# Attention on one core: SyncE issues the two rows of maxima ahead of the fills, and one latent load in each of three steps

## The chip, the cores and the metric

The kernel runs on one core of one Trainium2 chip. The metric is device time in microseconds (us). Three timed runs of the kernel before took 691.86, 695.33 and 696.31 us; their median is 695.33 us.

## What is computed

One transformer block on 8 batches of 512 tokens with 128 channels. The tokens are normalised; to them are added a causal attention with 16 heads of width 8, whose queries, keys and values are lifted to a latent width of 32 with a rotary embedding, and a mixture of 7 experts of which each token takes one, with a shared expert beside it. Cut to the attention that the change touches:

```python
q_lat = q @ q2l_w.T + q2l_b
k_lat = k @ kv2l_w.T + kv2l_b
q_lat = q_lat * cos + rotate_half(q_lat) * sin      # k_lat alike
q_for_k = q_lat @ wqk_w.T + wqk_b
att = einsum('bhql,bhkl->bhqk', q_for_k, k_lat) * L ** (-0.5)
att = softmax(where(causal, att, -inf), axis=-1)
y_lat = einsum('bhqk,bhkl->bhql', att, v_lat)
```

## The kernel before, in words

The program has three stages: a prologue (normalisation, projections, the shared expert, routing), the attention, and the experts. The change lies in the attention stage alone.

The attention handles 64 steps; a step is one head for a pair of batches, and four steps that follow each other are a group (G), whose latent queries and keys are made together. The loop runs `for n in range(FIRST, LAST)` on every engine, each with its own order of instructions, held together by semaphores. In iteration n:

- TensorE computes scores S of step n+2 (L1205), transposed scores ST of step n (L1220), the transpose of the maxima of step n+1 (L1228), the products of the probabilities with V of step n-1 (L1173), and a share of the next group's projections (L1189, L1251). It goes through four slots; in slot 0 comes the first pair of S and of ST, and so on.
- VectorE takes the row maxima of S (L1319), and makes the low half of the transposed maxima (L1326), after which `mxT_copied` is raised.
- ScalarE computes the exponentials of ST (L1108, eight in an iteration, of which TensorE's ST i+2 waits for number i), the high half of the maxima (L1115), and copies a group's keys into `dkq` (L1094).
- GpSimd masks the diagonal (L1080) and makes parts of `dkq`.
- SyncE moves data by DMA, all on one queue, and waits in order for what each needs:
  - three **fills** a step: 256 KB each from `dkq` into one of the five slots of `KQ` (L1000), for step n+4. TensorE reads the slot from S of that step on, that is two iterations later.
  - two rows of **maxima** a step: 4 KB in all, from `mxT` into two more rows of the same slot (L1006), for step n+1. The first ST of step n+1 cannot begin before they have landed (`mx_in`), since the maxima are subtracted inside that product.
  - three **latent loads** a group: 256 KB each from DRAM into `stk` (L983), for group G+1, and, twice in sixteen steps, a 512 KB transfer of `xres` (L1013, L1019).

A `part` from 0 to 3 says where in a group an iteration stands: n = -7 has part 0, so the iterations n = 0, 4, 8 and so on have part 3.

`dkq` has two halves, one for even and one for odd groups. The half that a group's keys go into was read by the fills of two groups earlier, so ScalarE's copy waits for them, in part 3 and with the exponentials of that iteration before and behind it:

```python
                if G >= 2 and f == 0:
                    for m in range(HG * (G - 2), HG * (G - 1)):
                        act.wait_ge(filled[m % SLOTS], 48 * (m // SLOTS + 1))
                nc.scalar.copy(dkq[:, KH, G % 2, half], tk1[:, half]).then_inc(kh_ready, 1)
```

In iteration n of part 3 these are the fills of steps n to n+3; those of step n+3 are issued in iteration n-1. There are 14 such copies, at n = 0, 4, ..., 52.

Of the kernel before, what the change touches and what calls it, by code (L numbers as in the profile page):

```python
# [6 lines left out]
F32 = mybir.dt.float32  # L7
# [12 lines left out]
L = 32  # L20
# [8 lines left out]
PT = 2 * T  # L29
QT = T // P  # L30
STEPS = PAIRS * H
GROUPS = STEPS // HG
SLOTS = 5
SBANKS = 3
KROWS = 3 * L
# [867 lines left out]
def attention(nc, d, bank, sem, sb, early, late, wout, wl2, v_all, stk, dkq, w13, w13_in, mixed_out, latent, out):  # L903

    KQ = sb("KQ", [P, 2, SLOTS, PT], F32R)
# [11 lines left out]
    mxT = sb("mxT", [2 * QT, 2, 2, P], F32R)  # L917
# [13 lines left out]
    stk_in = [sem(f"stk_in{i}") for i in range(2)]  # L931
# [4 lines left out]
    mx_in = [sem(f"mx_in{i}") for i in range(2)]  # L936
    s_ready, s_max = sem("s_ready"), sem("s_max")
    mxT_ready, mxT_high, mxT_copied = sem("mxT_ready"), sem("mxT_high"), sem("mxT_copied")
# [5 lines left out]
    def chunk(n):  # L944

        k = n - FIRST
        return 1 + k // HG, k % HG

    def live(G):

        return 1 <= G < GROUPS
# [22 lines left out]
    with nc.Block() as block:  # L974
        @block.sync
        def _(sp):
            def load_latents(G):

                pair, g = G // G_PER_PAIR, G % G_PER_PAIR
                if G >= 3:  # L980
                    sp.wait_ge(pa_ready, 8 * (G - 2))
                for r, hl in enumerate((0, 0, 1)):
                    sp.dma_start(stk[L * r:L * (r + 1), G % 2, :, :].bitcast(F32),  # L983
                                 latent[hl, :, L * g:L * (g + 1), PT * pair:PT * (pair + 1)].rearrange("k i n -> i k n")
                                 ).then_inc(stk_in[G % 2], 16)

            for n in range(FIRST, LAST):
                G, part = chunk(n)
                m = n + 4
                if 0 <= m < STEPS:  # L990
                    g, h, slot = m // HG, m % HG, m % SLOTS
                    if h == 0 and g:
                        sp.wait_ge(kl_ready, 2 * g)
                        sp.wait_ge(qh_ready, 2 * g)
                        sp.wait_ge(ql_ready, 2 * g)
                    if m >= SLOTS:
                        sp.wait_ge(st_ready, 8 * (m - SLOTS) + 8)
                    rows = slice(L * h, L * (h + 1))
                    for r, parts in enumerate((slice(KH, QH + 1, 2), slice(KH, QL + 1, 3), slice(KL, QH + 1))):
                        sp.dma_start(KQ[L * r:L * (r + 1), :, slot, :].bitcast(F32),  # L1000
                                     dkq[rows, parts, g % 2, :].bitcast(F32)).then_inc(filled[slot], 16)
                m = n + 1
                if 0 <= m < STEPS:
                    sp.wait_ge(mxT_copied, m + 1)
                    for hl in range(2):
                        sp.dma_start(KQ[KROWS + hl:KROWS + hl + 1, 1, m % SLOTS, :].bitcast(F32),  # L1006
                                     mxT[:, m % 2, hl, :].bitcast(F32)).then_inc(mx_in[m % 2], 16)
                if part == 0 and live(G + 1):
                    load_latents(G + 1)
                if n % H == 6 and 0 <= n - H < STEPS:  # L1010
                    pair = n // H - 1
                    sp.wait_ge(o_added, 2 * pair + 2)
                    sp.dma_start(out[PT * pair:PT * (pair + 1), :].rearrange("(t p) c -> p t c", p=P),  # L1013
                                 xres[:]).then_inc(mixed_out, 16)
                if n % H == 7 and 0 <= n < STEPS:
                    pair = n // H
                    if pair:
                        sp.wait_ge(mixed_out, 16 * pair)
                    sp.dma_start(xres[:], out[PT * pair:PT * (pair + 1), :].rearrange("(t p) c -> p t c", p=P)  # L1019
                                 ).then_inc(xres_in, 16)  # L1020

            for m in range(STEPS - HG, STEPS):
                sp.wait_ge(filled[m % SLOTS], 48 * (m // SLOTS + 1))
            sp.dma_start(w13, d["w13"]).then_inc(w13_in, 16)
            for half in range(2):
                sp.wait_ge(o_added, 2 * (PAIRS - 1) + half + 1)
                rows = slice(PT * (PAIRS - 1) + T * half, PT * (PAIRS - 1) + T * (half + 1))
                sp.dma_start(out[rows, :].rearrange("(t p) c -> p t c", p=P),
                             xres[:, QT * half:QT * (half + 1), :]).then_inc(mixed_out, 16)
# [576 lines left out]
```

## Time and profile before

| | |
|---|---|
| median of three runs | 695.33 us (691.86 to 696.31) |
| the profiled execution's own time | 692.87 us |
| its span, first to last instruction | 691.2 us |
| TensorE busy | 620.4 us, 90% of the span |
| VectorE busy | 488.0 us, 71% |
| ScalarE busy | 374.4 us, 54% |
| GpSimd busy | 379.3 us, 55% |
| mean granted TensorE clock | 0.95 |

The 64 attention steps run from about 156 to 573 us of the span, at some 6.4 us each. The profiled execution has 1.7 us outside its span. A busy share is an average over the stages, and ends of matmuls are modelled in the trace, so waits are read from the trace and not from the busy share.

### The profile page before, as it was taken

To read this page: it belongs to the slowest core of one execution; us is meant where nothing else is said; L and a number is where in the kernel's file an instruction comes from. 1 tells how busy PE (TensorE), PEld (TensorE's weight loads), DVE (VectorE), ACT (ScalarE), POOL (GpSimd) and SP (SyncE) were. 2 spreads that over 40 slices of the span, in tenths; PEclk is the share of its full clock that TensorE was granted. 3 is DMA by queue.
4 is the path that set the end of the run, shared out by engine and by line. 5 is a ranking of instruction groups with operands and counts; after the bars stand their busy time and mean duration, and the time that the engine had idled before them with its cause. 6 is when DMAs were issued, how large, how long until landed. Compare 5 with 4: busy or idle time off the path is not lost. (4 is left out here: it accounts for less than half of the span.)

```text
span 691.2 us, 13300 instructions
## 1 busy us (share of the span) xinstructions
PE 620.4 (90%) x3770; PEld 419.2 (61%) x3770; DVE 488.0 (71%) x1698; ACT 374.4 (54%) x912; POOL 379.3 (55%) x476
## 2 busy tenths in 40 slices
PE   5689999279999999999999999999999995799994
PEld 4568777136565565555555655555655543799993
DVE  5468664268888888888888888887876643566663
ACT  5773342126766766666666667576566564322220
POOL 8000768555665765665666556656554222266665
PEclk9789999558999999999999999999999998799998
DMA  8515964677688677597776677785558615633332
GB/s 271 184 61 182 280 206 134 140 156 154 133 181 186 129 174 163 116 201 173 150 166 139 143 167 183 161 170 122 110 116 193 124 39 201 179 32 28 31 32 24
DMA packets 58118, 99.06 MB, mean 143 GB/s; under 512 B 7072, under 2 KB 36640, under 8 KB 57792
## 3 DMA queue, kind: packets, MB, share of 16 engines
q1 hardware_dynamic: 50384, 89.61, 55.3%
q0 software_dynamic: 7376, 7.55, 6.1%
q10 hardware_dynamic: 288, 1.05, 0.5%
q8 instruction: 33, 0.54, 0.3%
q14 instruction: 37, 0.30, 0.1%
HBM read 27.47 MB, written 19.87 MB: 68 GB/s over the span
## 5 line engine op out<-in xcount | busy, mean ns | idle before, releaser
L1108 ACT ACTIVATE prob<-bank 128x512 f32<-128x512 f32 (+3 forms) x512 | 210.6, 435 | 132.7 <-PE bank L1220 132.4
L1319 DVE CUSTOM_DVE_ANT_0 scratch<-bank,late 128x512 bf16<-128x512 f32 (+3 forms) x512 | 228.5, 489 | 53.8 <-PE bank L1205 47.4
L1080 POOL TENSOR_SCALAR_AFFINE_SELECT prob<-prob 128x256 f32<-128x256 f32 x256 | 104.5, 408 | 176.0 <-ACT prob L1108 174.3
L1205 PE MATMUL bank<-KQ 96*128 96x256 f32 (+2 forms) x512 | 164.4, 396 | 2.3 <-DVE mx L1319 1.2
L1205 PEld LDWEIGHTS bank<-KQ 96*128 96x128 f32 x512 | 86.0, 193 | 104.3 <-issue 62.1
L1220 PE MATMUL bank<-KQ 98*128 98x256 f32 (+2 forms) x512 | 138.8, 345 | 5.0 <-DMA KQ<-mxT 3.2
L1173 PE MATMUL bank<-prob,v_all 128*18 128x256 f32 (+3 forms) x1024 | 105.5, 439 | 0.4 <-POOL prob L1080 0.2
L1220 PEld LDWEIGHTS bank<-KQ 98*128 98x128 f32 x512 | 88.2, 190 | 23.7 <-DMA KQ<-mxT 6.6
L1412 POOL DMA_INDIRECT out<-ye,token x38 | 59.2, 1557 | 37.4 <-DVE ye L1531 22.3
L1189 PE MATMUL bank<-stk,wl 96*128 96x512 f32 x120 | 53.2, 443 | 14.9 <-PEq L271 7.6
L341 POOL DMA_INDIRECT sorted_x<-xn,pos x32 | 32.6, 1019 | 52.3 <-DVEq L796 43.6
L1435 ACT ACTIVATE g<-bank 128x352 f32<-128x352 f32 x38 | 17.6, 464 | 62.3 <-PE bank L1445 62.3
L1302 DVE SCALAR_TENSOR_TENSOR tq<-bank,late 128x512 f32<-128x512 f32 x60 | 44.8, 747 | 5.0 <-PE bank L1189 5.0
L1302 DVE SCALAR_TENSOR_TENSOR tk<-bank,late 128x512 f32<-128x512 f32 x60 | 44.8, 747 | 4.7 <-PE bank L1189 4.7
L1319 DVE DVE_READ_ACCUMULATOR2_ANT mx<- 128x1 f32 x512 | 42.5, 83 | 0.0
L1046 POOL TENSOR_TENSOR tq<-tq 128x512 f32<-128x512 f32 x30 | 38.3, 1278 | 7.5 <-DVE tq L1302 7.3
L1518 DVE TENSOR_TENSOR gg<-g,bank 128x352 f32<-128x352 f32 x38 | 19.8, 521 | 31.6 <-ACT g L1435 31.6
L1173 PEld LDWEIGHTS bank<-prob,v_all 128*18 128x18 f32 x1024 | 17.4, 96 | 37.8 <-issue 22.4
L1059 POOL TENSOR_TENSOR dkq<-tq,dkq 128x512 fp32r<-128x512 f32 x30 | 38.8, 1292 | 2.7 <-ACT tq L1137 2.7
L1040 POOL TENSOR_TENSOR tk<-tk 128x512 f32<-128x512 f32 x30 | 38.3, 1278 | 1.9 <-DVE tk L1302 1.8
L1052 POOL TENSOR_TENSOR dkq<-tk,dkq 128x512 fp32r<-128x512 f32 x30 | 38.8, 1293 | 0.0
L1189 PEld LDWEIGHTS bank<-stk,wl 96*128 96x128 f32 x120 | 24.2, 201 | 21.5 <-issue 11.0
(170 smaller groups left out, 1003.8 us busy)
## 6 DMA issues: line engine op xcount, KB each, us to landing
KQ<-dkq SPq DMA_DIRECT2D x192, 256.0 KB, 4.3
stk<-latent SPq DMA_DIRECT2D x48, 256.0 KB, 4.3
latent<-qkH SPq DMA_DIRECT2D x8, 512.0 KB, 2.8
latent<-qkL SPq DMA_DIRECT2D x8, 512.0 KB, 4.1
x<-in_x SPq DMA_DIRECT2D x12, 256.0 KB, 4.8
sorted_x<-pad_sb POOLq DMA_DIRECT2D x10, 260.0 KB, 5.1
xs<-sorted_x SPq DMA_DIRECT2D x5, 520.0 KB, 8.8
dkq<-in_w SPq DMA_DIRECT2D x1, 2464.0 KB, 8.5
```

The costliest lines, as they stand in the source:

```text
L1040: nc.gpsimd.tensor_tensor(tk1[:, half], tk1[:, half], tk2[:, half], ALU.add).then_inc(k_added, 1)
L1052: nc.gpsimd.tensor_tensor(dkq[:, KL, G % 2, half], tk1[:, half], dkq[:, KH, G % 2, half].bitcast(F32), ALU.subtract).then_inc(kl_ready, 1)
L1059: nc.gpsimd.tensor_tensor(dkq[:, QL, G % 2, half], tq2[:, half], dkq[:, QH, G % 2, half].bitcast(F32), ALU.subtract).then_inc(ql_ready, 1)
L1080: nc.gpsimd.affine_select(out=diag, in_=diag, compare_op=ALU.is_ge, fill=0.0, base=0, pattern=[[0, 2], [1, P]], channel_multiplier=-1).the ...
L1108: nc.scalar.activation(prob[:, n % 2, cell, at:at + PW[j]], ST[i % 2][:, lo - q0:T - q0], ACT.Exp, scale=SCALE).then_inc(exp_done, 1)
L1173: last = nc.tensor.matmul(Y[L * q:L * q + YW, c0:T], vs[:, 2 * QT * pair + QT * b + j, at:at + YW], prob[:, m % 2, cell, at_p:at_p + PW[j] ...
L1189: nc.tensor.matmul(PA[:], wl2[:, kd, :], stk[:, G % 2, 1 - part // 2, T * f:T * (f + 1)], start=True, stop=True).then_inc(pa_ready, 1)
L1205: nc.tensor.matmul(S[k % SBANKS][:, 0:w], KQ[0:KROWS, 1, m % SLOTS, T * b + P * q:T * b + P * (q + 1)], KQ[0:KROWS, 0, m % SLOTS, T * b:T ...
L1220: nc.tensor.matmul(ST[b][:, 0:T - q0], KQ[0:SROWS, 0, n % SLOTS, T * b + P * j:T * b + P * (j + 1)], KQ[0:SROWS, 1, n % SLOTS, T * b + q0: ...
L1302: nc.vector.scalar_tensor_tensor((t1, t2)[ab][:, half], PA[:], lat_b[:, kd:kd + 1], (cosr, sinr)[ab], ALU.add, ALU.mult).then_inc(pa_used, 1)
L1319: nc.vector.tensor_tensor_reduce(scratch[:, i % 2, 0:w], S[k % SBANKS][:, 0:w], mask[:, T - w:T], 1.0, MASKED, ALU.add, ALU.max, mx[:, m % ...
L1412: pool.indirect_dma_start(out, bass.IndirectOffsetOnAxis(token[:, t:t + 1], 0), ye[:, t % YRING, :], None, compute_op=ALU.add).then_inc(sc ...
```

## The change

In each iteration SyncE now first waits for the maxima and issues their two rows, and then issues the fills. The latent loads, which were issued three together in part 0, are issued one each in parts 0, 1 and 2, behind the fills; the wait for `pa_ready` stays ahead of the first of them. No other engine's code is touched, and the number and the size of the transfers stay the same.

```diff
-            def load_latents(G):
+            def load_latents(G, r):
                 pair, g = G // G_PER_PAIR, G % G_PER_PAIR
-                if G >= 3:
+                if G >= 3 and r == 0:
                     sp.wait_ge(pa_ready, 8 * (G - 2))
-                for r, hl in enumerate((0, 0, 1)):
-                    sp.dma_start(stk[L * r:L * (r + 1), G % 2, :, :].bitcast(F32),
-                                 latent[hl, :, L * g:L * (g + 1), PT * pair:PT * (pair + 1)].rearrange("k i n -> i k n")
-                                 ).then_inc(stk_in[G % 2], 16)
+                sp.dma_start(stk[L * r:L * (r + 1), G % 2, :, :].bitcast(F32),
+                             latent[(0, 0, 1)[r], :, L * g:L * (g + 1), PT * pair:PT * (pair + 1)
+                                    ].rearrange("k i n -> i k n")).then_inc(stk_in[G % 2], 16)
 
             for n in range(FIRST, LAST):
                 G, part = chunk(n)
+                m = n + 1
+                if 0 <= m < STEPS:
+                    sp.wait_ge(mxT_copied, m + 1)
+                    for hl in range(2):
+                        sp.dma_start(KQ[KROWS + hl:KROWS + hl + 1, 1, m % SLOTS, :].bitcast(F32),
+                                     mxT[:, m % 2, hl, :].bitcast(F32)).then_inc(mx_in[m % 2], 16)
                 m = n + 4
...
                         sp.dma_start(KQ[L * r:L * (r + 1), :, slot, :].bitcast(F32),
                                      dkq[rows, parts, g % 2, :].bitcast(F32)).then_inc(filled[slot], 16)
-                m = n + 1
-                if 0 <= m < STEPS:
-                    sp.wait_ge(mxT_copied, m + 1)
-                    for hl in range(2):
-                        sp.dma_start(KQ[KROWS + hl:KROWS + hl + 1, 1, m % SLOTS, :].bitcast(F32),
-                                     mxT[:, m % 2, hl, :].bitcast(F32)).then_inc(mx_in[m % 2], 16)
-                if part == 0 and live(G + 1):
-                    load_latents(G + 1)
+                if part < 3 and live(G + 1):
+                    load_latents(G + 1, part)
```

How SyncE's order moves is seen at an iteration of part 0 and the one behind it. Before, from the fills of a part 0 on:

```order
L1000 DMA KQ<-dkq 32x2x1024 [waits st_ready]
L1000 DMA KQ<-dkq 32x2x1024 x2
L1006 DMA KQ<-mxT 1x8x128 [waits mxT_copied]
L1006 DMA KQ<-mxT 1x8x128
L983 DMA stk<-latent 32x2x1024 [waits pa_ready]
L983 DMA stk<-latent 32x2x1024 x2
```

The changed program at the same place, with the iteration behind it (the lines have other numbers there: L992 is the maxima, L1005 the fills, L982 the latents):

```order
L992 DMA KQ<-mxT 1x8x128 [waits mxT_copied]
L992 DMA KQ<-mxT 1x8x128
L1005 DMA KQ<-dkq 32x2x1024 [waits st_ready]
L1005 DMA KQ<-dkq 32x2x1024 x2
L982 DMA stk<-latent 32x2x1024 [waits pa_ready]
L992 DMA KQ<-mxT 1x8x128 [waits mxT_copied]
L992 DMA KQ<-mxT 1x8x128
L1005 DMA KQ<-dkq 32x2x1024 [waits st_ready]
L1005 DMA KQ<-dkq 32x2x1024 x2
L982 DMA stk<-latent 32x2x1024
```

The fills now stand behind the wait for `mxT_copied` of their own iteration. Before, they stood behind that of the iteration ahead.

ScalarE's order does not move. In the first part 3 (n = 0), where its copy waits for fills, it stands in the kernel before like this, and in the changed program at the same place:

```order
L1108 ACTIVATE prob<-bank 128x512 [waits st_ready]
L1115 CAST mxT<-bank 8x128 [waits mxT_ready]
L1108 ACTIVATE prob<-bank 128x128 [waits st_ready]
L1094 CAST dkq<-tk 128x512 [waits filled2,filled1,filled3,filled0,k_added]
L1108 ACTIVATE prob<-bank 128x384 [waits st_ready]
L1108 ACTIVATE prob<-bank 128x256 [waits st_ready] x2
```

The copy waits for four steps' fills (`filled0` to `filled3`), and the exponentials of slot 1 (128x384 and the first 128x256) come right behind it.

## Rows read from the trace of the kernel before

**Rows 1.** The page's first line: the span and the instructions.

```profile
span 691.2 us, 13300 instructions
```

**Rows 2.** Waits: who waited for whom; us in total, times, longest us.

```profile
ACT prob L1108 <- PE bank L1220: 132.4, 205, 3.9
...
PEld bank L1205 <- DVE mx L1319: 41.4, 129, 1.0
...
PEld bank L1220 <- DMA KQ<-mxT: 6.6, 9, 1.4
...
PE bank L1220 <- DMA KQ<-mxT: 3.2, 7, 1.1
```

**Rows 3.** Waits of SyncE's queue, the same columns.

```profile
SPq L1006 <- DVE mxT L1326: 77.8, 64, 4.5
```

**Rows 4.** Timeline, TensorE: start, us, operation; first ST of steps 45 to 48.

```profile
454.44 0.52 PE L1220 MATMUL bank<-KQ 98*128 98x512 f32 x2
...
460.87 0.51 PE L1220 MATMUL bank<-KQ 98*128 98x512 f32 x2
...
468.51 0.61 PE L1220 MATMUL bank<-KQ 98*128 98x512 f32 x2 [1.08 <-DMA KQ<-mxT]
...
475.13 0.51 PE L1220 MATMUL bank<-KQ 98*128 98x512 f32 x2
```

**Rows 5.** Timeline of SyncE's issues, iterations 43 to 46.

```profile
440.04 1.97 SPq L1000 DMA_DIRECT2D KQ<-dkq  x3
443.16 1.45 SPq L1006 DMA_DIRECT2D KQ<-mxT  x2
...
457.70 1.38 SPq L983 DMA_DIRECT2D stk<-latent  x3
459.32 2.19 SPq L1000 DMA_DIRECT2D KQ<-dkq  x3
462.43 1.72 SPq L1006 DMA_DIRECT2D KQ<-mxT  x2
```

**Rows 6.** Tile KQ, SyncE: the third fill of step 47, and its landing.

```profile
L1000 SPq DMA_DIRECT2D KQ<-dkq x1: 593/593/593, 441.4 to 441.4; - x1
...
DMA to landing us min/median/max: 4.2/4.2/4.2
```

**Rows 7.** Stretch: us, busy by engine, PEclk, share of the DMA engines, GB/s.

```profile
441.50:445.10 3.60, 3.60 (x27) 2.48 (x25) 3.11 (x14) 2.71 (x8) 3.51 (x5) 1.00 0.97 201
```

**Rows 8.** Timeline, ScalarE, iteration 44 (part 3).

```profile
449.35 0.60 ACT L1094 CAST dkq<-tk 128x512 fp32r<-128x512 f32 x1
449.92 0.77 ACT L1108 ACTIVATE prob<-bank 128x384 f32<-128x384 f32 x2
```

**Rows 9.** Timeline, TensorE, iteration 44: slot 0's first pair of ST, slot 2's.

```profile
448.04 0.51 PE L1220 MATMUL bank<-KQ 98*128 98x512 f32 x2
...
450.53 0.65 PE L1220 MATMUL bank<-KQ 98*128 98x256 f32 x2
451.06 1.10 PE L1251 MATMUL bank<-tq,late 128*128 128x512 f32 x2
```

**Rows 10.** Timeline, SyncE: maxima issued in the iteration ahead of n = 0, 8, 36.

```profile
153.06 1.49 SPq L1006 DMA_DIRECT2D KQ<-mxT  x2
...
204.32 1.42 SPq L1006 DMA_DIRECT2D KQ<-mxT  x2
...
389.12 1.45 SPq L1006 DMA_DIRECT2D KQ<-mxT  x2
```

**Rows 11.** Timeline, ScalarE: the copy into dkq in iterations 0, 8, 36.

```profile
158.09 0.60 ACT L1094 CAST dkq<-tk 128x512 fp32r<-128x512 f32 x1
...
210.39 0.60 ACT L1094 CAST dkq<-tk 128x512 fp32r<-128x512 f32 x1
...
396.34 0.60 ACT L1094 CAST dkq<-tk 128x512 fp32r<-128x512 f32 x1
```

**Rows 12.** DMA issues: count, KB each, median us from issue to landing.

```profile
out<-xres SPq DMA_DIRECT2D x3, 512.0 KB, 3.6
```

## The prediction

> **What bounds the kernel now.** I read the waits first. In 691.2 us [rows 1] TensorE's ST products waited for the rows of maxima 7 times, 3.2 us in all; counted from the weight load ahead of them it is 9 times and 6.6 us [rows 2]. That is all the change can win directly. SyncE itself is not late with the maxima: in all 64 steps its issue waited for VectorE's copy, 77.8 us in total [rows 3], so nothing that stands ahead of the maxima on SyncE holds their issue back. What is late is the landing. Read the timeline of iterations 45 and 46: three latents are issued from 457.70, three fills from 459.32, the maxima at 462.43 [rows 5], and ST of step 47 starts only at 468.51, after 1.08 us of waiting [rows 4]. All of it runs on one queue, and the DMA engines were 0.97 busy for the 3.6 us behind the fills of iteration 43 [rows 7]: the 4 KB stand behind up to 1.5 MB.
>
> Is a wait of TensorE given back later in the step? The starts of the first ST are at 454.44, 460.87, 468.51 and 475.13: steps of 6.43, 7.64 and 6.62 us [rows 4]. The step with the wait is 1.21 us longer, and the one behind it is not shorter. So time that TensorE loses in this loop is lost; I use that for gains and losses alike.
>
> **What the change removes.** The maxima go out at the same moment as before (VectorE's copy sets it), but with nothing fresh ahead of them. The fills of the iteration ahead were issued 1.48 us behind the last maxima and are in 5.6 us after their first issue: the third was issued at 441.4 and landed 4.2 later, at 445.6, and the first issue was at 440.04 [rows 5, 6]. That makes 7.1 us behind the last maxima, one latent more (a third of three fills' 3.6 us of transfer [rows 7], 1.2 us) makes 8.3; the next maxima come 6.4 us behind the last. They meet at most 1.9 us of old transfers, and of that their own issue takes 1.45 [rows 5]. In iteration 43 they had 4.9 us, from 443.16 [rows 5] to ST at 448.04 [rows 9]. I expect all waits of this kind to go. Price: between 3.2 and 6.6 us [rows 2]. The example lost 1.21 us of step for 1.08 us of wait, and the 7 waits with that 0.13 more each make 4.1; the weight loads' figure is the other end, and I take **4.9 us**, the middle of the two.
>
> **What it moves and delays.** Each fill is issued about 4.6 us later: 1.48 us behind the start of the maxima instead of 3.1 us ahead of it (440.04 against 443.16). Who waits for fills?
>
> TensorE's S of that step comes two iterations later. The fills land 7.1 us behind the maxima that go ahead of them, and S of their step starts a little under two steps, some 11 us, behind the same point: 4 us of cover, nothing lost. Should it shrink, TensorE would stop at L1205 in every step.
>
> The latents are needed from part 0 of the next group on, and the last of them now goes out in part 2, two steps ahead: covered by some 10 us. SyncE's own time is no limit: 1.45 + 1.97 + 0.46 (a third of 1.38) us of issuing [rows 5] in 6.4 us.
>
> ScalarE's copy L1094 is the one that does not have the cover. In iteration 44 it ran at 449.35 [rows 8], and the fills of step 47, which it waits for, had landed at 445.6, 3.7 us ahead. Now they would be issued at 443.16 + 1.45 + 0.03 = 444.64 and land 5.6 us later, at 450.24: the copy waits **0.9 us**. How long it waits depends on how far the copy is behind the maxima of the iteration ahead, against the 7.08 us that the fills need:
>
> - 6.19 us here [rows 5, 8]; six of the 14 copies are like it (n = 24, 28, 32, 40, 44, 48): 0.9 each, 5.4 us
> - 6.07 us at n = 8 [rows 10, 11]; four are like it (n = 4, 8, 12, 16): 1.0 each, 4.0 us
> - 7.22 us at n = 36, where the iteration ahead is longer [rows 10, 11]; three are like it (n = 20, 36, 52): nothing
> - 5.03 us at n = 0 [rows 10, 11]: 2.0 us
> - at n = 24 and n = 40 a 512 KB store of xres stands in the queue ahead of the fills, which lands 3.6 us after its issue when alone [rows 12]; most of it is over by then, and I add 0.5 us each (0 to 0.9): 1.0 us
>
> That is 12.4 us of ScalarE's time. Is it on the path? The exponentials of slot 1 follow the copy at once: it starts at 449.35, they at 449.92, and they end at 450.69; slot 2's pair of ST, which waits for them one by one, starts at 450.53 [rows 8, 9], so its second product starts with no more than 0.2 us to spare. Behind it come L1251 at 451.06 and the rest of TensorE's step. A copy that is 0.9 us late makes ST of slot 2 0.8 to 0.9 us late. By the steps of 6.43, 7.64 and 6.62 this is not made up, so I count **12.0 us**, with 11 times 0.2 less (10.2) as the lower end of a full loss. Bounds: nothing, if the fills were in time, and 14 us, if each landing were 0.2 us later.
>
> **The sum.** 692.87 - 4.9 + 12.0 = **700.0 us**, against the profiled execution's own time. The median of the runs shown is 2.5 us above that execution. If the slower runs are those with more late maxima, which the change takes away, this difference does not carry over, so I leave it out of the sum and have it in the range.
>
> A rule that speaks against the loss: the Trainium skill, "DMA: Bandwidth & Descriptors", section "Anatomy of one DMA", fits a DMA from GpSimd's queue as 2.0 us plus its bytes over 436 GB/s. By this, 256 KB land 2.6 us after their issue, the third fill 3.9 us after the first one's start instead of 5.6, the copy finds it landed, and the sum would be 688.0 us. The trace does not agree: the third fill took 4.2 us, and the engines moved 201 GB/s at a share of 0.97 [rows 6, 7].
>
> **The rivals.**
>
> *The fills are in time, and only the gain stays.* The copy at 6.19 us does not wait if three fills land within 4.7 us of their first issue instead of 5.6. For it: nothing queues ahead of them in part 2 any more, so they might run faster. Against it: nothing queued ahead of the fills of iteration 43 either, the maxima before them being 4 KB, and they took 5.6 us. It gives 692.87 - 4.9 = 688.0 us. This is the case on the other side, and 4.7 us is the point from which it decides. Chance 0.12.
>
> *TensorE makes up half of what ScalarE loses.* For it: ScalarE waits for ST 132.4 us in all, and weight loads wait for VectorE's maxima 41.4 us [rows 2], so a late ST can eat a later wait. Against it: the 1.08 us at step 47 were not made up. It gives 692.87 - 4.9 + 6.0 = 694.0 us. Chance 0.20.
>
> *The maxima stay late, too.* Now there is a latent in three iterations out of four instead of three in one, and the transfers of an iteration end up to 1.9 us behind the next maxima's start; if these landings keep the 5 us and more that 7 of them had, the gain is not there: 692.87 + 12.0 = 704.9 us. Against it: 1.9 us is less than what stood ahead of them at step 47, where three latents and three fills had been issued within 5 us. Chance 0.10.
>
> My forecast, gain and full loss, has 0.58.
>
> **Range and chances.** About 1% (7 us of 695.33) is what a measurement of this kernel can tell from no change. The forecast is 7.1 us above its execution's time and 4.7 us above the median, with 3.5 us either way for the landing, the two stores and the base: of its 0.58 I give 0.27 to slower and 0.31 to no change. The case of late maxima is slower (0.09) or at the border (0.01). Half made up is no change (0.20). Fills in time is 4.9 us, mostly no change (0.05), or faster if the runs that made the median had more late maxima (0.07). Together: slower 0.36, same 0.57, faster 0.07. The range reaches from 691.5, below the half made up case with its 2.5 us of uncertainty, to 705.5; left out are the case of fills in time and the far ends of the others, about 0.18.
>
> **What would show it.** No more waits of L1220 for KQ<-mxT on TensorE. ScalarE's line for the copy (L1093 there) idle 0.8 to 1.5 us ahead of it in ten iterations of part 3, about 2 us at n = 0, none at n = 20, 36, 52, released by KQ<-dkq. ST of slot 2 waiting for ScalarE in the same iterations, and those steps about 7.3 us long, all others of the plain kind 6.4. If the copy waits and the steps stay at 6.4, the made-up rival holds; if it does not wait, the first one. I would be wrong altogether if S (L1205) waited for fills, or if SyncE stood at a wait while VectorE's copy was long done.

## The result, and the profile after

The changed kernel takes **715.19 us** (median of 10 runs, 713.9 to 720.71) against 694.18 us for the kernel before (10 runs, 691.29 to 696.94): a ratio of 1.0321 [1.0289, 1.0353]. The forecast of 700.0 us had the direction and less than half of the size, and the time lies outside its range. The profiled execution took 713.11 us, 20.2 us more than that of before.

The first row of the page, against [rows 1]:

```profile
span 711.4 us, 13300 instructions
```

Where the 20.2 us are is read from the starts of TensorE's first ST in each iteration. From step 0 to step 63 the loop took 412.05 us before and 431.94 us after, 19.9 us more, so nearly all of it is in the attention. Sorted by the iteration's part, the iterations of parts 0 to 2 became 5.8 us shorter together (310.4 to 304.6) and those of part 3 25.7 us longer (101.6 to 127.4). The change brings a gain and a loss, in different iterations, as forecast; the loss is twice what it was taken for.

Waits of the changed kernel, against [rows 2] (us in total, times, longest; PE is the product, PEld the weight load that goes ahead of it; L1219 is ST, L1107 the exponentials, L1093 the copy into `dkq`), and behind them the kernel before's waits of ST for the exponentials (L1220 and L1108 there):

```profile
PEld bank L1219 <- ACT prob L1107: 22.5, 23, 3.1
...
ACT dkq L1093 <- DMA KQ<-dkq: 17.8, 12, 3.2
...
PE bank L1219 <- ACT prob L1107: 16.1, 15, 2.8
...
PEld bank L1219 <- DMA KQ<-mxT: 0.8, 1, 0.8
```

```profile
PEld bank L1220 <- ACT prob L1108: 4.6, 11, 0.8
...
PE bank L1220 <- ACT prob L1108: 1.3, 3, 0.5
```

ST's wait for the maxima is gone but for one of 0.8 us, at the last step, where the kernel before has it too (9 times and 6.6 us before). In its place ScalarE's copy waits for fills 12 times, 17.8 us, a row that did not exist before, and ST's waits for ScalarE's exponentials grew from 1.3 us to 16.1 at the product.

SyncE's issues around iteration 47, against [rows 5], and ScalarE in iteration 48, against [rows 8]:

```profile
488.44 1.43 SPq L992 DMA_DIRECT2D KQ<-mxT  x2
489.91 1.97 SPq L1005 DMA_DIRECT2D KQ<-dkq  x3
491.93 1.25 SPq L982 DMA_DIRECT2D stk<-latent  x1
494.88 1.43 SPq L992 DMA_DIRECT2D KQ<-mxT  x2
```

```profile
494.45 0.26 ACT L1107 ACTIVATE prob<-bank 128x128 f32<-128x128 f32 x1
495.77 0.62 ACT L1093 CAST dkq<-tk 128x512 fp32r<-128x512 f32 x1 [1.06 <-DMA KQ<-dkq]
496.29 0.76 ACT L1107 ACTIVATE prob<-bank 128x384 f32<-128x384 f32 x2
```

The maxima go out at 488.44, the fills 1.47 us behind them, and a latent behind the fills, where before three latents stood in one iteration. The copy starts 7.33 us behind the maxima, after 1.06 us in which ScalarE did nothing, and the exponentials stand behind it. TensorE in the same iteration, against [rows 9], with the next step's first ST:

```profile
496.83 0.71 PE L1219 MATMUL bank<-KQ 98*128 98x256 f32 x2 [0.88 <-ACT prob L1107]
...
500.83 0.51 PE L1219 MATMUL bank<-KQ 98*128 98x512 f32 x2
```

ST of slot 2 lost 0.88 us, and this step took 7.51 us against 6.40 before. That is the plain case. Iteration 4 is the other one. Busy time by stretch of the changed kernel (us, then PE, PEld, DVE, ACT, POOL, the granted clock, DMA share, GB/s): the step up to behind its wait, the stretch that follows, the rest, and the whole; then iteration 12 and iteration 48 as a whole:

```profile
185.33:189.40 4.07, 3.02 (x22) 1.79 (x20) 3.67 (x14) 2.19 (x6) 1.33 (x3) 1.00 0.65 157
189.45:192.85 3.40, 3.40 (x8) 1.98 (x8) 0.90 (x3) 2.44 (x6) 1.92 (x3) 0.50 0.90 180
192.90:194.50 1.60, 1.60 (x11) 0.54 (x11) 0.80 (x3) 1.21 (x3) 0.62 (x2) 1.00 0.49 110
185.33:194.51 9.18, 8.13 (x39) 4.37 (x38) 5.42 (x19) 5.91 (x14) 3.93 (x7) 0.81 0.71 157
240.35:247.94 7.59, 6.50 (x40) 3.51 (x38) 5.18 (x19) 5.63 (x14) 3.52 (x6) 1.00 0.74 164
493.31:500.83 7.52, 6.64 (x40) 3.53 (x39) 5.19 (x19) 5.71 (x14) 3.58 (x6) 1.00 0.74 163
```

In iteration 4 TensorE's granted clock fell from 1.00 to 0.50 (2.4 to 1.2 GHz) right behind its idle time, and stayed there for 3.4 us in which TensorE was busy throughout. The step took 9.18 us. Steps 12 and 48 with the same kind of wait kept the clock and took 7.5 to 7.6. TensorE's rows show it, L1250 being the next group's projection, which took 1.10 us in [rows 9]:

```profile
189.02 0.85 PE L1219 MATMUL bank<-KQ 98*128 98x256 f32 x2 [1.05 <-ACT prob L1107]
189.66 1.91 PE L1250 MATMUL bank<-tq,late 128*128 128x512 f32 x2
190.59 1.63 PE L1204 MATMUL bank<-KQ 96*128 96x256 f32 x2
```

The clock fell so in five of the 14 iterations of part 3, n = 0, 4, 16, 24 and 40. The first is not like the others: in the kernel before, too, step 0 began at the lower level. Step 0 as a whole, before and after:

```profile
156.62:162.53 5.91, 5.91 (x22) 4.79 (x22) 4.81 (x20) 4.54 (x12) 3.69 (x5) 0.66 0.56 115
```

```profile
156.01:166.18 10.17, 7.33 (x23) 5.28 (x22) 5.07 (x20) 5.00 (x13) 3.72 (x5) 0.70 0.80 171
```

All this is one execution of 12 on record, with the highest mean clock of them (0.945; the others 0.927 to 0.944); where the clock fell in the others is not on record.

| iteration n | copy's wait, forecast | copy's wait, measured | step before | step after | clock fell |
|---|---|---|---|---|---|
| 0 | 2.0 | 3.24 | 5.91 | 10.17 | yes |
| 4 | 1.0 | 1.23 | 6.29 | 9.18 | yes |
| 8 | 1.0 | 1.52 | 6.29 | 7.95 | |
| 12 | 1.0 | 1.27 | 6.28 | 7.59 | |
| 16 | 1.0 | 1.20 | 6.29 | 9.25 | yes |
| 20 | 0 | 0.02 | 6.99 | 6.99 | |
| 24 | 1.4 | 1.78 | 6.40 | 9.79 | yes |
| 28 | 0.9 | 1.04 | 6.40 | 7.47 | |
| 32 | 0.9 | 1.10 | 6.41 | 7.57 | |
| 36 | 0 | 0.79 | 7.01 | 7.70 | |
| 40 | 1.4 | 1.79 | 6.40 | 9.80 | yes |
| 44 | 0.9 | 1.81 | 6.40 | 8.24 | |
| 48 | 0.9 | 1.06 | 6.40 | 7.51 | |
| 52 | 0 | 0 | 7.01 | 7.01 | |

### The profile page after: what moved, and what is told of

It reads as the page before. It is cut to its first block and busy times, and to the rows that moved or that the text cites. A ratio compares the mean times of both kernels' runs of the same rounds, so it can differ in the third digit from the quotient of the medians.

```text
span 711.4 us, 13300 instructions
## 1 busy us (share of the span) xinstructions
PE 626.6 (88%) x3770; PEld 422.1 (59%) x3770; DVE 488.4 (69%) x1698; ACT 375.7 (53%) x912; POOL 379.3 (53%) x476
## 3 DMA queue, kind: packets, MB, share of 16 engines
q10 hardware_dynamic: 288, 1.05, 0.5%
## 5 line engine op out<-in xcount | busy, mean ns | idle before, releaser
L1107 ACT ACTIVATE prob<-bank 128x512 f32<-128x512 f32 (+3 forms) x512 | 210.6, 435 | 127.5 <-PE bank L1219 127.1
L1204 PE MATMUL bank<-KQ 96*128 96x256 f32 (+2 forms) x512 | 168.1, 403 | 2.1 <-DVE mx L1318 0.9
L1219 PE MATMUL bank<-KQ 98*128 98x256 f32 (+2 forms) x512 | 140.8, 349 | 16.6 <-ACT prob L1107 16.1
L1204 PEld LDWEIGHTS bank<-KQ 96*128 96x128 f32 x512 | 87.5, 196 | 107.2 <-issue 64.3
L1219 PEld LDWEIGHTS bank<-KQ 98*128 98x128 f32 x512 | 89.5, 193 | 36.4 <-ACT prob L1107 22.5
L1250 PE MATMUL bank<-tq,late 128*128 128x512 f32 x60 | 37.8, 716 | 2.8 <-ACT yT L1126 2.2
```

The costliest lines, as they stand in the source:

```text
L1107: nc.scalar.activation(prob[:, n % 2, cell, at:at + PW[j]], ST[i % 2][:, lo - q0:T - q0], ACT.Exp, scale=SCALE).then_inc(exp_done, 1)
L1204: nc.tensor.matmul(S[k % SBANKS][:, 0:w], KQ[0:KROWS, 1, m % SLOTS, T * b + P * q:T * b + P * (q + 1)], KQ[0:KROWS, 0, m % SLOTS, T * b:T ...
L1219: nc.tensor.matmul(ST[b][:, 0:T - q0], KQ[0:SROWS, 0, n % SLOTS, T * b + P * j:T * b + P * (j + 1)], KQ[0:SROWS, 1, n % SLOTS, T * b + q0: ...
```

## The experiments

My theory after the result: the later fills make ScalarE's copy late, TensorE loses that in full, and on top of it the idle time costs it its clock. Rivals: it is the latents, spread over three steps, and not the order; or TensorE makes up part of a copy's delay, and the rest of the loss has another cause. Each ratio is against the kernel before, run beside it on the same chip.

**The order alone.** `e1_order_only` is the changed kernel with the three latents together in part 0 again.

```diff
-                if part < 3 and live(G + 1):
-                    load_latents(G + 1, part)
+                if part == 0 and live(G + 1):
+                    for r in range(3):
+                        load_latents(G + 1, r)
```

> The changed order (maxima, then fills), with the three latent loads together in part 0 as before. Theory (ScalarE's copy into dkq waits for the fills that are now issued behind the maxima, and TensorE loses that time, with a lower clock on top): the copy waits 0.9 us or more in at least ten iterations, 10 to 18 us in all, and the time is 703 to 716 us. Rival (the latents, spread over three iterations, are what makes the fills land late): the copy hardly waits, 690 to 697 us.

719.92 us against 696.65, ratio 1.0362 [1.0295, 1.043]. Its waits:

```profile
ACT dkq L1094 <- DMA KQ<-dkq: 13.5, 12, 2.8
...
PEld bank L1220 <- DMA KQ<-mxT: 12.1, 12, 2.0
PE bank L1220 <- ACT prob L1108: 11.5, 12, 2.2
...
PE bank L1220 <- DMA KQ<-mxT: 8.2, 9, 1.7
```

The order alone does the harm: the copy waits without any spread latents, 13.5 us in 12. That is 4.3 us less than with them, 1.1 of it at n = 48, where in this run the copy itself came late, in a stretch of lowered clock. And the maxima are late again, 12 times instead of 9, as the rival of the late maxima had it, though not of the change as a whole. So the loss is made up otherwise: of the 25.5 us by which the loop is longer than before (437.55), 16.1 are in part 3 and 9.4 in the other iterations, which the expectation had left out; the time lies above its 716 us. SyncE's issues in a part 0 and the iteration behind it show why the maxima are late:

```profile
477.12 1.98 SPq L1005 DMA_DIRECT2D KQ<-dkq  x3
479.14 3.23 SPq L982 DMA_DIRECT2D stk<-latent  x3
482.41 1.42 SPq L992 DMA_DIRECT2D KQ<-mxT  x2
```

The latents are issued until 482.37 and the maxima go out 0.04 us later, behind all of them.

**The latents alone.** `e2_latents_only` has the order of before (fills, then maxima), and one latent each in parts 0, 1 and 2.

> The order of before (fills, then maxima), with one latent load in each of parts 0, 1 and 2. Theory: the copy into dkq does not wait, the maxima have one latent and not three ahead of them, their late landings go, and the time is 4 to 5 us under the kernel before, near 689.5 us. Rival (the spread latents do the harm): 705 us or more.

692.35 us against 696.65, ratio 0.9938 [0.9908, 0.9967]; no copy waits, and the waits for maxima fell to less than two thirds of [rows 2]:

```profile
PEld bank L1219 <- DMA KQ<-mxT: 4.1, 5, 1.2
...
PE bank L1219 <- DMA KQ<-mxT: 1.9, 3, 0.8
```

So the spread latents are a small gain, and the rival that blames them falls: the iterations of parts 0 to 2 are 3.9 us shorter than before (306.5 against 310.4). Of the late maxima neither half of the change takes all away; the changed kernel has one left.

**A copy that comes later.** If the copy is what costs, it can be put where the fills have landed. `e3_copy_late` is the changed kernel with ScalarE's two copies of part 3 behind its exponentials 5 and 7 of the iteration instead of 1 and 5.

```diff
-                if part == 3 and i in (1, 5) and live(G):
-                    high_k(G, i // 4)
+                if part == 3 and i in (5, 7) and live(G):
+                    high_k(G, i // 7)
```

> The changed kernel, with ScalarE's two copies of part 3 moved from behind exponentials 1 and 5 to behind exponentials 5 and 7, where the fills have landed. Theory: its waits for KQ<-dkq fall from 17.8 us to under 2 us, TensorE's ST of slot 2 no longer waits, the clock stays at its upper level in the attention steps, and the time is 688 to 692 us. Rival (late fills hurt in another place, or the order on SyncE does): 705 us or more although the copy doesn't wait.

694.34 us against 696.65, ratio 0.998 [0.9949, 1.001]. The order of SyncE's issues is that of the change, and the loss is gone:

```profile
PEld bank L1219 <- DMA KQ<-mxT: 3.6, 5, 0.9
...
PE bank L1219 <- ACT prob L1107: 1.9, 4, 0.6
...
PE bank L1219 <- DMA KQ<-mxT: 1.0, 2, 0.6
...
ACT dkq L1093 <- DMA KQ<-dkq: 0.6, 1, 0.6
```

The loop took 408.84 us, 3.2 less than before. With the long steps gone, some waits for the maxima are back that the changed kernel did not show: five instead of one, at n = 1, 9, 25, 41 and 63; at 9, 25 and 41 the maxima are issued behind a load of `xres`. The time is not as good as the 688 to 692 us expected: in the one execution with a profile, the stage behind the loop took 126.1 us against 122.5, with the granted clock at 0.50 at three places around the loop's end. Whether that is so in the other runs is not known.

**TensorE kept busy.** `e4_pe_busy` is the changed kernel in which TensorE, in part 3, ahead of the ST that waits, issues a product of S seven times instead of once (the same result into the same place), which fills its idle time with matmuls (the product's arguments are left out here, as is the line that it replaces).

```diff
+                again = 6 if n >= 0 and part == 3 and live(G) and slot == 2 and b == 1 else 0
+                for _ in range(1 + again):
+                    last = nc.tensor.matmul(...)
+                last.then_inc(s_ready, 1)
```

> The changed kernel, with S of slot 2's second product issued seven times instead of once in the iterations in which the copy waits, so that TensorE works through a part of its wait. Theory with the clock: the copy waits as long as in the changed kernel, but the four drops of the granted clock to 0.5 in the attention steps do not come (or fewer), and the time falls by about 1.7 us for each, to 707 to 710 us. Rival (the steps of more than 9 us are long for another reason): 714 us or more.

709.98 us against 696.65, ratio 1.0204 [1.0154, 1.0254], so by the two ratios more work made the changed kernel some 1.1% faster. The copy still waits, 15.9 us in 11 against 17.8 in 12, and in iteration 4 on the timeline 1.18 us against 1.23; there S, seven times and once, reaches up to ST; and the clock of that iteration stays at 1.00 (waits, timelines of ScalarE and of TensorE, and the stretch):

```profile
ACT dkq L1093 <- DMA KQ<-dkq: 15.9, 11, 3.0
```

```profile
187.16 0.62 ACT L1093 CAST dkq<-tk 128x512 fp32r<-128x512 f32 x1 [1.18 <-DMA KQ<-dkq]
```

```profile
186.62 1.65 PE L1206 MATMUL bank<-KQ 96*128 96x256 f32 x8
...
188.23 0.71 PE L1222 MATMUL bank<-KQ 98*128 98x256 f32 x2
```

```profile
184.59:192.11 7.52, 7.52 (x45) 4.49 (x44) 5.27 (x19) 5.63 (x14) 3.56 (x6) 1.00 0.76 166
```

No stretch of the loop behind iteration 0 has a lowered clock any more. The steps that had one went from 9.18, 9.25, 9.79 and 9.80 to 7.52, 7.65, 8.06 and 7.75: 7.0 us in four, and the loop from 431.94 to 425.57. The copy waited 0.7 us less in these four, which leaves 6.3, 1.6 each, as the price of the clock. The six steps in which the copy waited and the clock had not fallen (n = 8, 12, 28, 32, 44, 48) took 46.3 us together in the changed kernel and 46.1 here, so the repeated products change nothing else there. Where the copy had nothing to wait for they cost 0.4 us (n = 20 and 52, 7.0 to 7.4).

**How much of a ScalarE delay TensorE loses.** `d1_one_copy`, `d2_two_copies` and `d3_three_copies` are the kernel before, with one, two or three copies into a spare tile ahead of ScalarE's copy of part 3. They take the place of a wait, with all DMAs as they were. The edit of d1 in the copy's function; the other two have 2 and 3 for its 1:

```diff
+                if f == 0 and G >= 2:
+                    if G > 2:
+                        act.wait_ge(spared, 1 * (G - 2))
+                    for i in range(1):
+                        nc.scalar.copy(spare[:, i, :], tk1[:, half]).then_inc(spared, 1)
                 nc.scalar.copy(dkq[:, KH, G % 2, half], tk1[:, half]).then_inc(kh_ready, 1)
```

> The kernel before, with one copy more of the same size (0.57 us) on ScalarE ahead of each of the 14 copies of part 3 that would wait for the fills. If TensorE loses all that ScalarE loses there (theory): 11 to 14 times 0.57, 6 to 8 us, ratio 1.009 to 1.012, and no drop of the granted clock more than before. If half is made up (rival): 3 to 4 us, ratio 1.004 to 1.006.

> The same with two copies more, 1.14 us. All lost: 14 to 16 us, ratio 1.020 to 1.023; where TensorE is now idle for more than 1 us, some iterations may in addition show a granted clock of 0.5, about 1.7 us each. Half made up: 7 to 8 us, ratio 1.010 to 1.012.

> The same with three copies more, 1.71 us. All lost: 22 to 24 us, and with the clock falling in several of the 14 iterations 3 to 15 us more: ratio 1.035 to 1.055, steeper than from one copy to two. Without an effect of the clock: ratio 1.032 to 1.035, on the line of the first two.

703.01, 710.31 and 719.22 us against 696.47: ratios 1.0085 [1.005, 1.0119], 1.0207 [1.015, 1.0263] and 1.0339 [1.0264, 1.0414]. The first ST of iteration 8 and of the next, in the kernel before and with one, two and three copies:

```profile
209.09 0.51 PE L1220 MATMUL bank<-KQ 98*128 98x512 f32 x2
...
215.37 0.51 PE L1220 MATMUL bank<-KQ 98*128 98x512 f32 x2
```

```profile
210.35 0.51 PE L1227 MATMUL bank<-KQ 98*128 98x512 f32 x2
...
217.08 0.51 PE L1227 MATMUL bank<-KQ 98*128 98x512 f32 x2
```

```profile
211.06 0.51 PE L1227 MATMUL bank<-KQ 98*128 98x512 f32 x2
...
218.30 0.51 PE L1227 MATMUL bank<-KQ 98*128 98x512 f32 x2
```

```profile
214.06 0.51 PE L1227 MATMUL bank<-KQ 98*128 98x512 f32 x2
...
221.82 0.51 PE L1227 MATMUL bank<-KQ 98*128 98x512 f32 x2
```

Steps of 6.28, 6.73, 7.24 and 7.76: the first copy costs 0.45 us, each further one 0.52, which is a copy's spacing on ScalarE. What stands in ScalarE's way there is lost in full, and the rival of the half made up falls. It falls by the steps: d1's ratio alone lies between the two that were expected. In d3 the clock fell too, but at n = 4 and n = 20 only (steps of 9.36 and 9.89), and its ratio is in the range that was expected without an effect of the clock, though its interval reaches into the other; in d1 and d2 the clock did not fall in the loop behind iteration 0.

**The store of xres.** At n = 24 and 40 the store's issue in iteration n-2 and its bytes stand ahead of the fills; a load of `xres`, issued in iteration n-1, stands behind them, and behind those of n = 8. `e7_change_stores_moved` is the changed kernel with the store and the load of `xres` moved off these iterations; `e6_stores_moved` does the same to the latents alone.

```diff
-                if n % H == 6 and 0 <= n - H < STEPS:
+                if n % H == 8 and 0 <= n - H < STEPS:
...
-                if n % H == 7 and 0 <= n < STEPS:
+                if n % H == 12 and 0 <= n < STEPS:
```

> The order of before with the latents spread, and the store and the load of xres moved to iterations of part 3, which have no latent (iterations 24, 40, 56 and 12, 28, 44, 60). Theory (the waits that are left for the maxima come from a latent and a 512 KB transfer ahead of them): the waits of L1219 for KQ<-mxT fall under 1 us, and the time is 1 to 2 us under the kernel with the latents alone, some 5 us under the kernel before, ratio 0.990 to 0.993. Rival (they come from elsewhere): ratio 0.994 as without the move.

> The changed kernel, with the store and the load of xres moved to iterations of part 3 (24, 40, 56 and 12, 28, 44, 60). If it is the 512 KB store ahead of the fills that makes the copy wait 1.78 us at n = 24 and 40, the copy waits about 1.0 us there, as in most others; the waits for KQ<-dkq fall from 17.8 to about 16 us, and the time is 1 to 5 us under the changed kernel (ratio 1.025 to 1.031), by whether the clock still falls in these iterations. Rival (the store has no part in it): 1.8 us there as before, ratio 1.032.

e7 took 711.84 us against 696.95, ratio 1.0221 [1.0175, 1.0266]. The copy at n = 24, in the changed kernel and in e7:

```profile
327.42 0.62 ACT L1093 CAST dkq<-tk 128x512 fp32r<-128x512 f32 x1 [1.78 <-DMA KQ<-dkq]
```

```profile
325.98 0.62 ACT L1093 CAST dkq<-tk 128x512 fp32r<-128x512 f32 x1 [1.18 <-DMA KQ<-dkq]
```

That is 0.6 us less there and 0.47 less at n = 40 (1.79 to 1.32). But the load went as well as the store, and at n = 8, which had the load alone, the copy's wait fell by 0.39 (1.52 to 1.13). So the two together cost 0.5 to 0.6 us; the store's own share is not shown. In e7 the clock stayed at 1.00 at n = 24 and 40 (steps of 7.61 and 7.76). It fell at n = 0, 4, 12 and 44. e6 took 691.6 us against 696.47, ratio 0.9941 [0.9908, 0.9973]: the waits for maxima fell once more (PEld 1.2 us in 3, where under 1 us was expected), but its time cannot be told from that of the latents alone.

**The best of it.** `e9_latents_copy_late` has the order of before, the spread latents, and the later copies.

> The order of before with the latents spread, and ScalarE's two copies of part 3 behind exponentials 5 and 7. Here no copy waits for fills, so this is the price of the later place alone. Theory: nothing, ratio 0.994 as with the latents alone. Rival (the later place itself costs something, which is why the changed kernel with late copies came to 0.998): ratio 0.997 to 0.999.

691.19 us against 696.95, ratio 0.9915 [0.9885, 0.9945], a loop of 408.2 us. It beats both kernels; from e2 the intervals do not tell it apart. So the later place of the copies costs nothing here. Why e3, which has the same copies, stays at 0.998 is not settled. The waits for maxima are nearly the same, here those of e9:

```profile
PEld bank L1219 <- DMA KQ<-mxT: 3.0, 5, 0.9
```

And the long stage behind the loop does not set e3 apart: in e9's profiled execution it took 125.6 us.

## Why the prediction was wrong

**The gain: right, with some luck.** All waits for the maxima but one went, and the steps of parts 0 to 2 became 5.8 us shorter where 4.9 were forecast. But 3.9 of this comes with the spread latents alone (e2), and without the long steps of part 3 five waits are left and the gain is 4.9 (e3): the loss hid some of the waits that the forecast took for gone. SyncE's issue does not bound: it still waits for VectorE's maxima in 62 of 64 steps, 159.2 us. S (L1204) never waits for fills.

**Who pays: right.** ScalarE's copy is the one that waits, in every iteration that the forecast named and, against it, at n = 36, and TensorE loses it in full. Fills in time falls by the changed kernel's trace, half made up by d1 to d3, late maxima by the wait of 0.8 us.

**The size of the loss: wrong.** The failed step is the sum of "12.4 us of ScalarE's time", counted at 12.0 on TensorE with 14 us as its upper bound; it measured 25.7. Against a forecast of 700.0 the profiled execution is 13.1 us longer: 13.7 from this term, 0.9 back from the larger gain, 0.3 from outside the loop. Two things were missing in it.

First, the fills' landing. The copy waits 17.8 us, 5.4 more. "5.6 us after the first issue" came from one iteration that had nothing behind its fills. It holds where that is still so: at n = 52, when no latents are left, the fills landed 7.09 us behind the maxima (7.08 forecast). Elsewhere a latent follows at once on the same queue, and in the plain iterations the fills landed at 7.2 to 7.4; in the same iterations of e1, without that latent, at 7.1 to 7.3, but for n = 20 with 7.6. The forecast counted what stands ahead of a transfer and not what is issued behind it. The copy also starts 0.10 us behind the landing, which was taken as nothing. At n = 24 and 40 the 0.5 us for the store came out in size (0.6 and 0.47 in e7), in part by luck, since e7 moved the load too, which the sum did not have. Most of the 5.4 us, 3.5, is at n = 0, 8, 36 and 44, where the fills landed at 7.6 to 8.0. At n = 8 it went from 7.6 to 7.2 when the load behind the fills was moved (e7). Of the other three I know no cause that an experiment shows; they landed at 7.4 to 7.6 without the latents behind them (e1). At 36 a block of instructions is fetched over the DMA engines in that stretch, and at 44 too; but so it is at 20, 28 and 52, where the fills landed at 7.1 to 7.2, so the fetch alone does not decide it:

```profile
q8 instruction: 1, 0.02, 1.2%
```

Second, and larger, TensorE's clock, a term that the sum does not have. The forecast turned a wait into lost time one for one, because in the one step of before that it read with a wait it was so (1.08 us of wait, 1.21 of step). After the idle time of the changed kernel the granted clock fell to 0.50 in five iterations, for some 3.4 us in each. e4 took four of these away without taking the copy's wait away, and won 7.0 us in them, 6.3 without the copy's shorter waits. The changed kernel alone says the same: less the step before and the copy's wait, the four steps are 1.6 to 1.8 us too long, 6.6 together. Step 0 is 1.0 too long by this count; it had part of its lowered clock before the change, and e4 left its drop in place. So of the 13.7 missing, 5.4 are waits, some 7.6 the clock (an estimate, with the 1.0 of step 0 counted in), and 0.4 the step from 12.4 to 12.0, for the copies' waits were lost in full; 0.3 is left over. The mean granted clock of the run shows little of this: 0.945 against 0.95.

The Trainium skill's fit of a DMA from GpSimd's queue ("DMA: Bandwidth & Descriptors", section "Anatomy of one DMA"), by which the copy would not have waited, is answered by the trace of these DMAs from SyncE's: the copy waits, 12 times, 17.8 us.

**Open.** What decides whether the clock falls. It is not the length of the idle alone: it fell behind 1.05 us (n = 4) and 1.01 (n = 16) and did not behind 1.09 (n = 12), 1.33 (n = 8) and 1.63 (n = 44); in e7 it fell behind 1.08 (n = 12) and not behind 1.14 (n = 40); and in d3 it fell in one of ten iterations with 1.25 us of idle (n = 4) and in one of three with 0.97 to 1.10 (n = 20). Nor are the landings at n = 0, 36 and 44 explained, or the gap between e3 and e9.

## What to carry to other kernels

Where a transfer is moved back in a queue, find every buffer that it releases, the engine that waits to write there, and what stands behind that wait; here the harm was not at the reader of the data but at the next writer of its source. Take a landing time from a stretch with the same traffic behind the transfer as the new order has, not only ahead of it. And where a change brings idle time into a TensorE that was busy throughout, give the sum a term for its clock and the range a tail for it: here 1.09 us of idle made the step 1.3 us longer at n = 12, and 1.05 us made it 2.9 us longer at n = 4.

## What was unexpected of the hardware

Seven matmuls where one would do made a kernel faster (1.0321 to 1.0204), because TensorE did not stand idle. And a latent issued right behind three fills held SyncE for 1.25 us at the median, where in a row of three latents behind the maxima each took 0.43. It is the place and not the row that does it: in e2 each latent goes out alone, behind the maxima, and took 0.43 as well. In the changed kernel, then before, then in e2 (duration in ns, min/median/max):

```profile
L982 SPq DMA_DIRECT2D stk<-latent x9: 587/1252/1332, 392.7 to 465.6; - x9
```

```profile
L983 SPq DMA_DIRECT2D stk<-latent x9: 427/427/433, 405.3 to 458.7; - x9
```

```profile
L982 SPq DMA_DIRECT2D stk<-latent x11: 425/433/433, 382.2 to 469.9; - x11
```

It cost nothing here, since SyncE had time to spare.
